# A weight transpose moved from the DMA queue to TensorE and VectorE, in a gated cross-attention and feed-forward block

## The chip, the cores and the metric

The kernel runs on one core of a Trainium2 chip. The metric is the device time of one execution in microseconds, lower is better; the time given is the median of three runs.

## The reference

The block takes x (8 batches of 100 rows, width 512), a context (8 batches of 722 rows) and weights. It has two halves, each added to x with a gate:

```
x = x + tanh(g_xattn) * xattn(ctx, ctx, layernorm(x))
x = x + tanh(g_ffn)   * ffn(layernorm(x))

xattn: kp = k Wk^T; vp = v Wv^T + bv; qp = q Wq^T + bq
       softmax(qp kp^T / sqrt(512)) vp Wo^T + bo
ffn:   h = bit_linear(x, w1)        # w1 is [2048, 512]
       h = silu(depthwise_conv1d(h, 3 taps along the rows))
       bit_linear(h, w2)            # w2 is [512, 2048]
bit_linear(x, w): x rounded to int8 by its row maximum,
       w rounded to -1, 0, 1 by scale = 1 / mean(|w|):
       clip(round(w * scale), -1, 1) / scale
```

Both products of the feed-forward contract over the last axis of the weight, so both weights, once they are ternary, are needed transposed. Computing the mean of |w| needs the whole weight first.

## The kernel before, in words

Everything stays in on-chip memory; work is ordered by one list of steps, made by `timeline()`. Each engine walks the same list and does its part of every step, so an engine's order is the list's order, and semaphores join the engines. Main steps are those of attention, batch by batch: `kt` (TensorE transposes a context tile into PSUM, ScalarE or VectorE copies it out), `scores`, `exp` (ScalarE), `norm` (VectorE), `pt` (transposes of the probabilities), `pv` (probabilities times context), `y` (output product), `xb` and `res` (residual, VectorE). Fill steps are all else: `wot`, `m2` and `bvo` (folding Wv, Wo and their biases), the preparation of w1 and w2, and then for each of three groups of batches (2, 3 and 3 of them) the second layernorm `ln2`, the feed-forward tiles `ff`, the quantisation `am1`, `am2`, `quant` and the second product `f2`. `weave()` (lines 87 to 102) puts fill steps between main steps; `FILL_CUTS` (line 69) says how many fill steps have been placed by the end of each batch, `LATENCY` (line 62) how many main steps must lie in front of some of them.

A weight comes in four chunks of 128 x 2048. SyncE loads a chunk into `wraw` (`load_w`, line 387), ScalarE sums its absolute values (`wsum`, line 779), TensorE and VectorE make the mean (`wmean`, lines 603 and 1012), ScalarE scales and rounds a chunk to int8 (`wi`, line 792), and POOL clips it to -1..1 and writes it as bf16 over the first half of the raw chunk (line 841; for w2 it also permutes it). SyncE then issues a DMA transpose of the chunk into `w1t` or `w2t` (`turn_w`, lines 391 to 398) and, after w1's, the load of w2's chunk into the same place. SyncE issues in its own order (lines 414 to 435), so context loads stand behind transposes there.

PSUM has eight banks: `tr0` and `tr1` for `kt`, two for `sc`, one each for `pvb` and `yb`, and `ff0`, `ff1` for the fill steps. `claim()` makes TensorE wait until the last reader of a bank is done before it writes there. The context has three buffers; context b is loaded when `pv` of batch b-3 is done. The transposed w1 is first read by `ff 0 0` (line 638), the transposed w2 by the first `f2` (line 662).

Of the kernel before, what the change touches and what calls it, by code (L numbers as in the profile page):

```python
# [17 lines left out]
BF16 = mybir.dt.bfloat16  # L18
I8 = mybir.dt.int8
ALU = mybir.AluOpType  # L20
# [3 lines left out]
P = 128  # L24
B, S, D = 8, 100, 512
T = 722
H = 2048
# [34 lines left out]
LATENCY = {"am2": 3, "xqt": 2, "xqt first": 3, "rbc": 1, "wmean": 4, "ff first": 0, "ln2": 8}  # L62
# [6 lines left out]
FILL_CUTS = [17, 22, 33, 50, 71, 88, 100, 116]  # L69
# [46 lines left out]
def timeline():  # L116


    def ff(g):
        return [("ff", g, j) for j in range(NJ + 3)]  # L120
# [32 lines left out]
    fill += [("wi", 0, 2), ("m2", 2), ("wi", 0, 3), ("m2", 3), ("bvo",)]  # L153
    fill += [("wsum", 1, c) for c in range(CHUNK)] + [("wmean", 1)] + [("wi", 1, c) for c in range(CHUNK)]
# [30 lines left out]
def build_kernel(nc, x, ctx_rows, g_xattn, g_ffn, wk, wv, bv, wq, bq, wo, bo, w1, conv_w, conv_b, w2, out):  # L185
    steps = timeline()
    stack = ExitStack()
    with stack:  # L188
# [42 lines left out]
        w1t = at(w1t_at, "w1t", [P, NJ * DK, P], BF16)  # L231
# [81 lines left out]
        def sem(name):  # L313
# [16 lines left out]
        xq_ps, bc_ps, wm_ps = (sem(n) for n in ("xq_ps", "bc_ps", "wm_ps"))  # L330
# [16 lines left out]
        wabs_ok, wtot_ok, winv_ok, wi_ok, wb_ok = (  # L347
            sem(n) for n in ("wabs_ok", "wtot_ok", "winv_ok", "wi_ok", "wb_ok"))

        w1t_ok, w2t_ok = [sem(f"w1t_ok{c}") for c in range(CHUNK)], sem("w2t_ok")  # L350
# [21 lines left out]
        def _(sp):  # L372
# [18 lines left out]
            def turn_w(m, c):  # L391

                sp.wait_ge(wb_ok, CHUNK * m + c + 1)
                src = wraw[:, c, :].bitcast(BF16)[:, 0:CW]
                if m == 0:
                    sp.dma_start_transpose(w1t[:, c * NJ:(c + 1) * NJ, :], src).then_inc(w1t_ok[c], 16)
                else:
                    sp.dma_start_transpose(w2t[:, :, c * P:(c + 1) * P], src).then_inc(w2t_ok, 16)

# [22 lines left out]
            for c in range(CHUNK):  # L422
                turn_w(0, c)
            for c in range(CHUNK):

                sp.wait_ge(w1t_ok[c], 16)
                load_w(1, c)
            sp.wait_ge(pv_ps, DK)
            load_ctx(NCTX)
            for c in range(CHUNK):  # L430
                turn_w(1, c)
            for b in range(NCTX + 1, B):
# [12 lines left out]
        def _(pe):  # L445
# [18 lines left out]
            for step in steps:  # L464
# [138 lines left out]
                elif kind == "wmean":  # L603
# [3 lines left out]
                    nc.tensor.matmul(ffb[1][:, 0:CHUNK], ones[:, :], wabs[:, m, :], start=True, stop=True).then_inc(wm_ps, 1)  # L607
                elif kind == "xqt":
# [18 lines left out]
                elif kind == "ff":  # L627
# [5 lines left out]
                    if j == 0:  # L633
                        pe.wait_ge(xqt_ok, GROUPS[g][1])
                        for c in range(CHUNK):
                            pe.wait_ge(w1t_ok[c], 16)
# [509 lines left out]
```

## Time and profile before

| | |
|---|---|
| median of 3 runs | 365.28 us (364.93 to 365.93) |
| the profiled execution | 365.93 us, span 364.1 us |
| TensorE matmul busy | 284.5 us (78%) |
| TensorE weight load busy | 202.1 us (56%) |
| VectorE busy | 201.2 us (55%) |
| ScalarE busy | 156.3 us (43%) |
| POOL busy | 107.0 us (29%) |
| mean granted TensorE clock | 0.872 |

The profile is of one execution. Busy time is a union of spans and counts no waiting; matmuls overlap each other in the pipeline, so their durations are longer than the distance between their starts. A line of a timeline merges neighbouring instructions of the same kind: start, length of the merged piece, engine, code line, operation, tiles, and how many. What stands in brackets is how long the engine was idle before it and what ended that.

### The profile page before, as it was taken

To read this page: it belongs to the slowest core of one execution; us is meant where nothing else is said; L and a number is where in the kernel's file an instruction comes from. 1 tells how busy PE (TensorE), PEld (TensorE's weight loads), DVE (VectorE), ACT (ScalarE), POOL (GpSimd) and SP (SyncE) were. 2 spreads that over 40 slices of the span, in tenths; PEclk is the share of its full clock that TensorE was granted. 3 is DMA by queue.
4 is the path that set the end of the run, shared out by engine and by line. 5 is a ranking of instruction groups with operands and counts; after the bars stand their busy time and mean duration, and the time that the engine had idled before them with its cause. 6 is when DMAs were issued, how large, how long until landed. Compare 5 with 4: busy or idle time off the path is not lost. (4 is left out here: it accounts for less than half of the span.)

```text
span 364.1 us, 4322 instructions
## 1 busy us (share of the span) xinstructions
PE 284.5 (78%) x1496; PEld 202.1 (56%) x1496; DVE 201.2 (55%) x426; ACT 156.3 (43%) x291; POOL 107.0 (29%) x132
## 2 busy tenths in 40 slices
PE   4944999989979989668799996778958575963284
PEld 2414899756537776538578784445826443531142
DVE  0085232330125137669677445679767854798592
ACT  3003137684367552488441324297631102967000
POOL 1007100024210981133226103053321902534090
PEclk9985599999998999957989997898989875887579
DMA  6999129906695259500421600000000000000002
GB/s 191 222 220 330 77 65 294 199 1 154 167 405 132 68 125 229 136 0 3 117 48 21 143 2 0 1 2 23 2 23 0 0 0 24 1 23 3 20 2 68
DMA packets 27952, 32.20 MB, mean 88 GB/s; under 512 B 17866, under 2 KB 17866, under 8 KB 26779
## 3 DMA queue, kind: packets, MB, share of 16 engines
q1 hardware_dynamic: 27930, 31.93, 32.9%
q8 instruction: 12, 0.20, 0.2%
q14 instruction: 10, 0.07, 0.1%
HBM read 26.09 MB, written 1.64 MB: 76 GB/s over the span
## 5 line engine op out<-in xcount | busy, mean ns | idle before, releaser
L861 POOL TENSOR_TENSOR z<-a,ab 128x300 f32<-128x300 f32 (+1 forms) x48 | 33.5, 698 | 77.3 <-DVE a L1076 77.3
L589 PE MATMUL pvb<-pt,ctx 120*128 120x100 f32 (+1 forms) x384 | 45.3, 275 | 1.8 <-ACT pt L743 1.8
L638 PE MATMUL ff<-xqt,w1t 128*128 128x300 bf16 (+1 forms) x192 | 35.4, 333 | 14.1 <-DVE u L1069 12.0
L589 PEld LDWEIGHTS pvb<-pt,ctx 120*128 120x128 f32 (+1 forms) x384 | 44.2, 191 | 3.8 <-issue 3.6
L568 PE MATMUL sc<-kt,qm 128*100 128x361 f32 x128 | 42.4, 480 | 0.0
L804 ACT ACTIVATE a<-u,convb,conv 128x300 f32<-128x300 f32 (+1 forms) x48 | 28.8, 600 | 18.6 <-DVE u L1069 18.6
L872 POOL TENSOR_SCALAR zq<-z_i 128x300 bf16<-128x300 int8 (+1 forms) x48 | 25.6, 558 | 34.9 <-DVE z_i L1114 34.9
L638 PEld LDWEIGHTS ff<-xqt,w1t 128*128 128x128 bf16 x192 | 19.9, 114 | 26.8 <-DVE u L1069 18.8
L549 PE MATMUL tr<-ident,ctx 120*128 120x120 f32 (+1 forms) x192 | 30.0, 281 | 3.9 <-ACT kt L722 3.2
L1076 DVE SCALAR_TENSOR_TENSOR a<-u,conv,a 128x297 f32<-128x297 f32 (+1 forms) x48 | 27.3, 569 | 7.9 <-ACT a L804 7.6
L549 PEld LDWEIGHTS tr<-ident,ctx 120*128 120x128 f32 (+1 forms) x192 | 24.7, 151 | 12.4 <-ACT kt L722 4.2
L977 DVE COPY kt<-tr 128x361 f32<-128x361 f32 x32 | 17.0, 531 | 26.0 <-PE tr L549 22.3
L568 PEld LDWEIGHTS sc<-kt,qm 128*100 128x100 f32 x128 | 20.9, 169 | 16.1 <-issue 1.8
L841 POOL TENSOR_SCALAR wraw<-w_i8a 128x2048 bf16<-128x2048 int8 x4 | 11.7, 2918 | 57.6 <-ACT w_i8a L792 57.6
L722 ACT ACTIVATE kt<-tr 128x361 f32<-128x361 f32 x32 | 15.0, 469 | 30.0 <-PE tr L549 30.0
L662 PE MATMUL yb<-w2t,zq 128*100 128x512 bf16 x96 | 25.1, 390 | 2.7 <-POOL zq L872 1.8
L1081 DVE TENSOR_REDUCE acc_q<-z 128x300 f32<-128x1200 f32 (+1 forms) x12 | 23.9, 1992 | 4.6 <-ACT z L812 4.6
L1114 DVE TENSOR_TENSOR z_i<-z,row_wide 128x300 int8<-128x300 f32 (+1 forms) x48 | 24.7, 578 | 0.1
L806 ACT ACTIVATE ab<-u,conv 128x300 f32<-128x300 f32 (+1 forms) x48 | 24.1, 503 | 0.0
L1069 DVE TENSOR_TENSOR u<-ff,row_wide 128x300 f32<-128x300 f32 (+1 forms) x48 | 20.4, 428 | 6.3 <-PE ff L638 6.0
L459 PE MATMUL yb<-m_h,pv_h 128*100 128x512 f32 x32 | 17.8, 556 | 5.7 <-DVE pv_l L997 4.2
L812 ACT ACTIVATE z<-z 128x300 f32<-128x300 f32 (+1 forms) x48 | 19.7, 412 | 3.6 <-POOL z L861 3.6
(156 smaller groups left out, 474.2 us busy)
## 6 DMA issues: line engine op xcount, KB each, us to landing
ctx<-in_ctx_dram SPq DMA_DIRECT2D x16, 720.0 KB
wraw<-in_L_ffn_w_dram SPq DMA_DIRECT2D x8, 1024.0 KB, 13.4
x_sb<-in_x_dram SPq DMA_DIRECT2D x2, 800.0 KB
out_dram<-x_sb SPq DMA_DIRECT2D x8, 200.0 KB
wq_sb<-in_L_xattn_Wq_dram SPq DMA_DIRECT2D x4, 256.0 KB, 4.3
wk_sb<-in_L_xattn_Wk_dram SPq DMA_DIRECT2D x4, 256.0 KB, 6.4
wv_sb<-in_L_xattn_Wv_dram SPq DMA_DIRECT2D x1, 1024.0 KB, 4.8
wo_sb<-in_L_xattn_Wo_dram SPq DMA_DIRECT2D x1, 1024.0 KB, 7.4
```

The source lines that it names most:

```text
L549: mm = nc.tensor.transpose(tr[bk][:, at0:at0 + r], cx[b % NCTX][0:r, i, k * P:(k + 1) * P], ident[0:r, 0:r])
L568: mm = nc.tensor.matmul(sc[0:S, c, 0:HALF], qm[:, k, b * S:(b + 1) * S], kt[:, k, c, :], start=(k == 0), stop=(k == DK - 1))
L589: mm = nc.tensor.matmul(pvb[:, k * S:(k + 1) * S], cx[b % NCTX][0:r, i, k * P:(k + 1) * P], pt[0:r, i, :], start=(i == 0), stop=(i == 5))
L638: mm = nc.tensor.matmul(ffb[j % 2][:, 0:w], w1t[:, j * DK + k, :], xqt[:, k, 0:w], start=(k == 0), stop=(k == DK - 1))
L662: mm = nc.tensor.matmul(f2_bank(g, b)[0][0:S, :], zq[:, j, i * S:(i + 1) * S], w2t[:, j, :], start=(j == 0), stop=(j == NJ - 1))
L804: nc.scalar.activation(a1[:, n % NBUF, 0:w], u[:, n % NBUF, 0:w], ACT.Identity, bias=convb[:, j:j + 1], scale=conv[:, j, 1:2]).then_inc(a1 ...
L806: nc.scalar.activation(ab[:, n % NBUF, 0:nb, 0:S], u[:, n % NBUF, 0:w].rearrange("p (b s) -> p b s", b=nb), ACT.Copy, scale=conv[:, j, 2:3 ...
L861: nc.gpsimd.tensor_tensor(z[:, j - 1, 0:w].rearrange("p (b s) -> p b s", b=nb), a1[:, n % NBUF, 0:w].rearrange("p (b s) -> p b s", b=nb), ...
L872: nc.gpsimd.tensor_scalar(zq[:, j, 0:w], z_i8[:, n % NI8, 0:w], 1.0, 0.0, ALU.mult, ALU.add).then_inc(hq_ok, 1)
L1076: nc.vector.scalar_tensor_tensor(a, v, conv[:, j - 1, 0:1], a, ALU.mult, ALU.add).then_inc(y1_ok, 1)
L1081: nc.vector.tensor_reduce(acc_q[:, q % 2, 0:w], z[:, q * QUAD:(q + 1) * QUAD, 0:w].rearrange("p j s -> p s j"), AX.X, ALU.max, apply_absol ...
L1114: nc.vector.tensor_tensor(z_i8[:, n % NI8, 0:w], z[:, j, 0:w], row_wide[:, 0:w], ALU.mult).then_inc(zi_ok, 1)
```

## The change

w1 and w2 are no longer transposed by DMA. For each chunk there are two new steps `wt`; in each TensorE makes eight bf16 transposes of 128 x 128 into one of the banks ff0 and ff1, and VectorE clips the 128 x 1024 result to -1..1 and copies it to `w1t` or `w2t`. POOL's step now only casts int8 to bf16, without clip and without permutation; for w2 TensorE reads every sixteenth column instead. `w1t` is laid out by contraction block first. The fill list gets 16 more steps, `FILL_CUTS` is moved up by 11 to 18, and SyncE's order has w2's chunk c loaded once both `wt` of w1's chunk c are done, then the contexts. VectorE's wait for w2 ahead of `ff 0 0` is gone.

```diff
-LATENCY = {"am2": 3, "xqt": 2, "xqt first": 3, "rbc": 1, "wmean": 4, "ff first": 0, "ln2": 8}
+LATENCY = {"am2": 3, "xqt": 2, "xqt first": 3, "rbc": 1, "wmean": 4, "wt": 0, "ff first": 0, "ln2": 8}
-FILL_CUTS = [17, 22, 33, 50, 71, 88, 100, 116]
+FILL_CUTS = [28, 36, 50, 67, 88, 105, 117, 134]
...
+    def wprep(m):
+        return [("wt", m, 0, 0), ("wt", m, 0, 1), ("wi", m, 2), ("wt", m, 1, 0),
+                ("wt", m, 1, 1), ("wi", m, 3), ("wt", m, 2, 0), ("wt", m, 2, 1), ("wt", m, 3, 0), ("wt", m, 3, 1)]
...
-    fill += [("wi", 0, 2), ("m2", 2), ("wi", 0, 3), ("m2", 3), ("bvo",)]
-    fill += [("wsum", 1, c) for c in range(CHUNK)] + [("wmean", 1)] + [("wi", 1, c) for c in range(CHUNK)]
+    fill += wprep(0)[:5] + [("m2", 2)] + wprep(0)[5:6] + [("m2", 3), ("bvo",)] + wprep(0)[6:]
+    fill += [("wsum", 1, c) for c in range(CHUNK)] + [("wmean", 1), ("wi", 1, 0), ("wi", 1, 1)] + wprep(1)
...
-            def turn_w(m, c):
-
-                sp.wait_ge(wb_ok, CHUNK * m + c + 1)
-                src = wraw[:, c, :].bitcast(BF16)[:, 0:CW]
-                if m == 0:
-                    sp.dma_start_transpose(w1t[:, c * NJ:(c + 1) * NJ, :], src).then_inc(w1t_ok[c], 16)
-                else:
-                    sp.dma_start_transpose(w2t[:, :, c * P:(c + 1) * P], src).then_inc(w2t_ok, 16)
...
             for c in range(CHUNK):
-                turn_w(0, c)
-            for c in range(CHUNK):
-
-                sp.wait_ge(w1t_ok[c], 16)
+
+                sp.wait_ge(wt_ps, 2 * (c + 1))
                 load_w(1, c)
-            sp.wait_ge(pv_ps, DK)
-            load_ctx(NCTX)
-            for c in range(CHUNK):
-                turn_w(1, c)
-            for b in range(NCTX + 1, B):
+            for b in range(NCTX, B):
...
+                elif kind == "wt":
+                    _, m, c, hf = step
+                    pe.wait_ge(wb_ok, CHUNK * m + c + 1)
+                    raw = wraw[:, c, :].bitcast(BF16)
+                    claim(f"ff{hf}", wt_ok, 2 * (CHUNK * m + c) + hf + 1)
+                    dst = ffb[hf][:, :].bitcast(BF16)
+                    if m == 0:
+                        for k in range(DK):
+                            for jj in range(2):
+                                j = 2 * hf + jj
+                                o = (k * 2 + jj) * P
+                                mm = nc.tensor.transpose(dst[:, o:o + P], raw[:, j * D + k * P:j * D + (k + 1) * P],
+                                                         ident_bf[:, :])
+                    else:
+                        for jj in range(8):
+                            j = 8 * hf + jj
+                            mm = nc.tensor.transpose(dst[:, jj * P:(jj + 1) * P], raw[:, j:H:NJ], ident_bf[:, :])
+                    mm.then_inc(wt_ps, 1)
...
-                        for c in range(CHUNK):
-                            pe.wait_ge(w1t_ok[c], 16)
+                        pe.wait_ge(wt_ok, 2 * CHUNK)
                     for k in range(DK):
-                        mm = nc.tensor.matmul(ffb[j % 2][:, 0:w], w1t[:, j * DK + k, :], xqt[:, k, 0:w],
+                        mm = nc.tensor.matmul(ffb[j % 2][:, 0:w], w1t[:, k, j * P:(j + 1) * P], xqt[:, k, 0:w],
...
-                    pe.wait_ge(w2t_ok, 16 * CHUNK)
+                    pe.wait_ge(wt_ok, 4 * CHUNK)
...
-                    dst, src = wraw[:, c, :].bitcast(BF16)[:, 0:CW], w_i8[c % 2][:, :]
-                    if m == 1:
-
-                        dst = dst.rearrange("p (j q) -> p j q", j=NJ)
-                        src = src.rearrange("p (q j) -> p j q", j=NJ)
-                    nc.gpsimd.tensor_scalar(dst, src, 1.0, -1.0, ALU.min, ALU.max).then_inc(wb_ok, 1)
+                    nc.gpsimd.tensor_scalar(wraw[:, c, :].bitcast(BF16)[:, 0:CW], w_i8[c % 2][:, :], 1.0, 0.0,
+                                            ALU.mult, ALU.add).then_inc(wb_ok, 1)
...
+                elif kind == "wt":
+                    _, m, c, hf = step
+                    dve.wait_ge(wt_ps, 2 * (CHUNK * m + c) + hf + 1)
+                    src = ffb[hf][:, :].bitcast(BF16)
+
+                    if m == 0:
+                        j0 = 4 * c + 2 * hf
+                        nc.vector.tensor_scalar(w1t[:, :, j0 * P:(j0 + 2) * P], src.rearrange("p (k x) -> p k x", k=DK),
+                                                1.0, -1.0, ALU.min, ALU.max).then_inc(wt_ok, 1)
+                    else:
+                        nc.vector.tensor_scalar(w2t[:, 8 * hf:8 * hf + 8, c * P:(c + 1) * P],
+                                                src.rearrange("p (j x) -> p j x", j=8),
+                                                1.0, -1.0, ALU.min, ALU.max).then_inc(wt_ok, 1)
...
-                        dve.wait_ge(w2t_ok, 16 * CHUNK)
```

The step list around the change, before:

```
kt 1 0 | kt 1 1 | wot 0 | exp 0 | wot 1 | kt 1 2 | wot 2 | kt 1 3 | wot 3 | norm 0 | kt 1 4 | kt 1 5 | pt 0
wmean 0 | wi 0 0 | m2 0 | wi 0 1 | kt 1 6 | kt 1 7 | m2 1 | pv 0 0 | wi 0 2 | pv 0 1 | m2 2 | pv 0 2 | wi 0 3
pv 0 3 | m2 3 | scores 1 0 | bvo | scores 1 1 | wsum 1 0 | scores 1 2 | wsum 1 1 | scores 1 3 | wsum 1 2
kt 2 0 | kt 2 1 | exp 1 | y 0 0 | kt 2 2 | wsum 1 3 | y 0 1 | kt 2 3 | norm 1 | y 0 2 | kt 2 4 | wmean 1
y 0 3 | kt 2 5 | xb 0 | res 0 | pt 1 | wi 1 0 | ...
```

and with the change:

```
kt 1 0 | wot 0 | kt 1 1 | wot 1 | exp 0 | wot 2 | wot 3 | kt 1 2 | kt 1 3 | norm 0 | kt 1 4
wmean 0 | wi 0 0 | m2 0 | wi 0 1 | m2 1 | wt 0 0 0 | kt 1 5 | wt 0 0 1 | pt 0 | wi 0 2 | wt 0 1 0 | kt 1 6
wt 0 1 1 | kt 1 7 | m2 2 | wi 0 3 | pv 0 0 | m2 3 | pv 0 1 | bvo | wt 0 2 0 | pv 0 2 | wt 0 2 1 | pv 0 3
wt 0 3 0 | wt 0 3 1 | scores 1 0 | wsum 1 0 | scores 1 1 | wsum 1 1 | wsum 1 2 | scores 1 2 | wsum 1 3
scores 1 3 | kt 2 0 | kt 2 1 | exp 1 | y 0 0 | wmean 1 | kt 2 2 | wi 1 0 | y 0 1 | kt 2 3 | norm 1 | wi 1 1
y 0 2 | kt 2 4 | wt 1 0 0 | y 0 3 | kt 2 5 | xb 0 | wt 1 0 1 | res 0 | pt 1 | wi 1 2 | ...
```

## Rows read from the trace of the kernel before

**Rows 1.** Busy time by stretch: PE, PEld, DVE, ACT, POOL; granted clock, DMA share, GB/s.

```profile
80.00:100.00 20.00, 20.00 (x90) 12.11 (x89) 3.78 (x6) 8.92 (x9) 6.77 (x4) 1.00 0.58 143
100.00:120.00 20.00, 17.58 (x95) 12.27 (x94) 7.84 (x18) 14.61 (x18) 3.24 (x2) 0.91 0.73 247
...
110.00:115.00 5.00, 5.00 (x25) 3.76 (x24) 1.97 (x8) 2.83 (x6) 0.00 (x0) 0.66 0.90 202
```

**Rows 2.** TensorE's waits, 60 to 160 us: total us, times, longest us.

```profile
PE tr L549 <- ACT kt L722: 3.2, 2, 2.2
PE ff L521 <- ACT wot L704: 1.7, 1, 1.7
...
PE tr L549 <- DMA ctx<-in_ctx_dram: 0.6, 1, 0.6
PE yb L614 <- POOL x_q L848: 0.6, 1, 0.6
```

**Rows 3.** SyncE's queue in order of time: start, us, what it issued.

```profile
81.12 15.16 SPq L396 DMA_TRANSPOSE w1t<-wraw  x4
...
121.98 14.31 SPq L398 DMA_TRANSPOSE w2t<-wraw  x4
136.34 1.14 SPq L378 DMA_DIRECT2D ctx<-in_ctx_dram  x2
```

**Rows 4.** TensorE in order of time, behind its waits.

```profile
74.42 0.75 PE L521 MATMUL ff<-ident,wo_sb 128*128 128x128 f32 x4 [1.69 <-ACT wot L704]
...
145.09 0.34 PE L614 MATMUL yb<-ident_bf,x_q 100*128 100x100 bf16 x4 [0.56 <-POOL x_q L848]
146.01 0.81 PE L549 MATMUL tr<-ident,ctx 120*128 120x120 f32 x6 [0.58 <-DMA ctx<-in_ctx_dram]
...
154.30 0.85 PE L638 MATMUL ff<-xqt,w1t 128*128 128x200 bf16 x8 [0.64 <-ACT xqt L767]
```

**Rows 5.** The bf16 transposes of xqt: duration ns min/median/max, first and last start.

```profile
L614 PEld LDWEIGHTS yb<-ident_bf,x_q x32: 95/98/148, 145.1 to 306.2; 100*128 100x128 bf16 x32
L614 PE MATMUL yb<-ident_bf,x_q x32: 204/208/286, 145.1 to 306.3; 100*128 100x100 bf16 x32
```

**Rows 6.** TensorE in order of time: f32 transposes, m2, and pv twice.

```profile
69.70 0.79 PE L549 MATMUL tr<-ident,ctx 120*128 120x120 f32 x6
70.33 1.13 PE L521 MATMUL ff<-ident,wo_sb 128*128 128x128 f32 x8
...
76.36 3.68 PE L530 MATMUL ff<-wot,wv_sb 128*128 128x512 f32 x8
...
134.09 5.57 PE L589 MATMUL pvb<-pt,ctx 120*128 120x100 f32 x48 [0.29 <-ACT pt L743]
...
192.40 5.57 PE L589 MATMUL pvb<-pt,ctx 120*128 120x100 f32 x48
```

**Rows 7.** VectorE by line and shape: busy us, mean ns; idle before.

```profile
L1052 DVE COPY row_wide<-yb 128x200 f32<-128x200 f32 x1 | 0.4, 355 | 0.0
...
L977 DVE COPY kt<-tr 128x361 f32<-128x361 f32 x17 | 9.1, 533 | 15.4 <-PE tr L549 11.8 <-issue 3.5
L990 DVE TENSOR_SCALAR probs<-probs,einv 100x722 f32<-100x722 f32 x4 | 2.4, 598 | 0.1
```

**Rows 8.** ScalarE in order of time: wsum, exp, wi.

```profile
63.07 1.91 ACT L779 ACTIVATE w_i8a<-wraw 128x2048 int8<-128x2048 f32 x1
64.87 0.20 ACT L779 ACTIVATION_READ_ACCUMULATOR w_i8a<-wraw 128x1 f32 x1
...
71.63 1.28 ACT L730 ACT_TABLE_LOAD   x1
72.93 0.86 ACT L730 ACTIVATE probs<-sc,nmax 100x722 f32<-100x722 f32 x1
...
77.11 2.00 ACT L792 ACTIVATE w_i8a<-wraw,winv 128x2048 int8<-128x2048 f32 x1
```

**Rows 9.** POOL's casts in order of time: the first of w1, the first of w2.

```profile
79.20 1.89 POOL L841 TENSOR_SCALAR wraw<-w_i8a 128x2048 bf16<-128x2048 int8 x1 [41.58 <-ACT w_i8a L792]
...
118.03 3.92 POOL L841 TENSOR_SCALAR wraw<-w_i8a 128x2048 bf16<-128x2048 int8 x1 [13.88 <-ACT w_i8a L792]
```

More of the change, by code:

```diff
@@ L230, in build_kernel @@
         w2t_at = region(NJ * D * 2)
-        w1t = at(w1t_at, "w1t", [P, NJ * DK, P], BF16)
+        w1t = at(w1t_at, "w1t", [P, DK, H], BF16)
         w2t = at(w2t_at, "w2t", [P, NJ, D], BF16)
@@ L329, in build_kernel @@
         kt_ps, sc_ps, pt_ps, pv_ps, y_ps = (sem(n) for n in ("kt_ps", "sc_ps", "pt_ps", "pv_ps", "y_ps"))
-        xq_ps, bc_ps, wm_ps = (sem(n) for n in ("xq_ps", "bc_ps", "wm_ps"))
+        xq_ps, bc_ps, wm_ps, wt_ps = (sem(n) for n in ("xq_ps", "bc_ps", "wm_ps", "wt_ps"))
         ff_ps, am_ps, f2_ps = (sem(n) for n in ("ff_ps", "am_ps", "f2_ps"))
@@ L346, in build_kernel @@
         xi_ok, xq_ok, xqt_ok, bcast_ok, diag_ok = (sem(n) for n in ("xi_ok", "xq_ok", "xqt_ok", "bcast_ok", "diag_ok"))
-        wabs_ok, wtot_ok, winv_ok, wi_ok, wb_ok = (
-            sem(n) for n in ("wabs_ok", "wtot_ok", "winv_ok", "wi_ok", "wb_ok"))
-        w1t_ok, w2t_ok = [sem(f"w1t_ok{c}") for c in range(CHUNK)], sem("w2t_ok")
+        wabs_ok, wtot_ok, winv_ok, wi_ok, wb_ok, wt_ok = (
+            sem(n) for n in ("wabs_ok", "wtot_ok", "winv_ok", "wi_ok", "wb_ok", "wt_ok"))
         u_ok, a1_ok, ab_ok, y1_ok, pre_ok, z_ok, acc_q_ok, acc_ok = (
```

## The prediction, made before the changed kernel had run

> **What bounds the kernel now.** I read four views. First the busy time by stretch: TensorE is busy 20.00 of 20 us from 80 to 100, at a granted clock of 1.00, and 17.58 from 100 to 120; VectorE has 3.78 and 7.84 us of work there, ScalarE 8.92 and 14.61 [rows 1]. The reader is to see that TensorE sets the pace and VectorE is mostly idle. The chain of waits reaches back only to 313 us, so for this stretch I went to TensorE's own waits: between 60 and 160 us they are few, the largest 2.2 and 1.0 on a kt drain of ScalarE (3.2 together), 1.7 on a wot drain, 0.6 on POOL's x_q and 0.6 on a context load [rows 2]. None names w1t or w2t. Third, SyncE: it issues the transposes from 81.12 and from 121.98 us, and only one row shows harm, the context load issued at 136.34 behind the second set, for which TensorE waits 0.58 us at 146.01 [rows 3, 4]. The first user of w1t starts at 154.30 [rows 4], 58 us after SyncE was done with w1. So the eight transposes cost the end of the kernel 0.6 us. Fourth, the durations of what resembles the new work [rows 5 to 9].
>
> After 160 us the step list stays the same but for a one-place shift of pt, kt, pv and scores among the ff and quant steps. Nothing there is tied to absolute time, so a delay at 146 us moves the end by as much.
>
> **The change, part by part.** The times below are where the trace of before puts the same step; the sum is made against its execution, 365.93 us (span 364.1 and 1.8 around it).
>
> Eight DMA transposes go. They give back the 0.6 us: context 4 is then issued as soon as pv 1 is done. Did their traffic slow TensorE? The 48 matmuls of pv take 5.57 us at 134 us, beside DMA, and 5.57 at 192 us [rows 6], so no.
>
> 128 bf16 transposes of 128x128 come onto TensorE. The nearest row is the xqt transpose, bf16, 100 columns moved: four in 0.34 us with 204 to 208 ns each, so one starts every (0.34-0.208)/3 = 44 ns, 0.44 ns a column, and the weight load (98 ns) is hidden [rows 4, 5]. At 128 columns that is 56 ns; 128 x 56 = 7.2 us, 0.45 us for each of the 16 wt steps. The upper bound is a weight load not overlapped, for the strided reads of w2 above all: 0.098-0.056 = 0.04 us each, 2.7 us on 64. The strided f32 loads of wot, which read every fourth element, do without it: eight transposes in 1.13 us, 141 ns each, against six of kt in 0.79, 132 ns each, unstrided and of 120 columns [rows 6]. I take 7.2; lower bound 128 x 44 ns = 5.6.
>
> This is work on the pacing engine in a stretch where nothing covers it. The Trainium skill (TensorE: Matmul & The Clock Gate, Part 4: PE-mode transpose) gives about 275 ns for such a transpose inside a kernel, and calls most of it access latency. Were that the spacing, the sum would be 128 x 0.275 = 35 us, an estimate by that page; the trace shows durations of that kind (208 ns) but starts 44 ns apart, so the price by the trace is the 7.2.
>
> 16 drains 128x1024 bf16 from PSUM come onto VectorE. Copies from PSUM take 355 ns for 200 f32 elements and 533 for 361 [rows 7], 1.11 ns an element with 0.13 us fixed; 1024 give 1.27 us. I walk with 1.2, some 19 us in all. From SBUF 722 f32 elements take 598 ns [rows 7]; with the same fixed part that is 0.65 ns an element, and a packed bf16 source at that rate would cost 0.8. I take the slower, since the copies read PSUM as the drains will, and keep 0.8 as the other end. VectorE has the room; what counts is who waits for a bank. The Trainium skill (VectorE: DVE Perf Modes, the perf-mode tier table) allows a PSUM source up to twice the plain rate, which speaks for the faster figure; the trace of before has no bf16 read of PSUM on VectorE to test it.
>
> POOL's casts of w2 go from 3.92 to 1.89 us, as those of w1 [rows 9], 8 us of POOL. POOL paces nothing here; its gain is already in the walk below, where wt waits for it.
>
> **The walk.** I laid the new order of steps out from 70 us on, with durations from the rows and 0.1 us or so for each hand-over, and noted each wait of TensorE that is new.
> (a) exp 0 moves behind wot 1 and ahead of wot 2 and 3 on ScalarE. kt 1 4 then waits for kt 1 2's drain behind the table load (1.28), exp (0.86 and its read) and two wot drains, until 75.8 [rows 8]; before, the stall ended at 74.42 and wot 3, kt 1 4, kt 1 5 and pt 0 came ahead of m2 0 at 76.36 [rows 4, 6]. m2 0 still starts at 76.4, but kt 1 5 and pt 0 (0.9 us) are not yet done: +0.9.
> (b) m2 0 and m2 1 (8 matmuls in 3.68, so some 3.4 for each set in a row [rows 6]) end at 83.2. wt 0 0 0 finds its chunk ready (POOL ends near 81). wt 0 0 1 needs bank ff1, whose readers are ScalarE's m2_h and VectorE's m2_l of m2 1, 512 elements each, 1.3 us together by the slope above: until 84.7, a wait of 0.7.
> (c) The next three claims (wt 0 1 0, wt 0 1 1, m2 2) come faster than 1.2-us drains: 0.1+0.9+0.4 = 1.4.
> (d) wt 0 2 0 claims ff0 straight behind bvo, whose drain is 512 elements from PSUM, 0.7 by the slope, and two hand-overs: 1.0.
> (e) Chunks 2 and 3 of w2 are now loaded only behind wt 0 2 and wt 0 3. ScalarE's four wsum (1.91 and a read of 0.2, 2.1 us each [rows 8]) run from 108.4 to 116.7; wmean 1 and kt 2 2 wait for that, 2.3 us, in place of the 2.2 at 109.3 [rows 2]: +0.1.
> (f) wmean 1 at 116.9, exp 1, kt 2 2, then wi 1 0 (2.00 [rows 8]) from 118.6 and POOL's cast (1.89 [rows 9]) to 122.5; TensorE is at wt 1 0 0 by 119.7: +2.8, if it runs at full clock. Before, the clock was 0.66 from 110 to 115 [rows 1], right behind the 2.2-us wait: 3.4 us at the lower of its two levels (1.2 GHz), where TensorE does half, so up to 1.7 us lost. That loss falls again here, but inside the wait for the cast, so net +1.1.
> (g) wt 1 1 to wt 1 3: 0.2 at wt 1 3 0, 0.4 at kt 3 5 and 0.5 at pt 2, because norm 2 is queued on VectorE behind two drains. The 1.0 us wait on a kt drain (the smaller of the two in [rows 2]) goes, as wi 1 3 has left its place: 1.1 against 1.0, taken as 0.
> Sum: 7.2+0.9+0.7+1.4+1.0+0.1+1.1 = 12.4, less 0.6 for the context load = 11.8, so 377.7 by the profiled execution. The median shown is 365.28, 0.65 less; so I forecast 377.1 us (+3.2%).
>
> Queued behind the new waits: for wb_ok, wt_ok and the ff claims, everything of TensorE, that is y, kt and pt of the attention chain. On SyncE, w2's loads now wait for wt_ps (wait 0 1: 88 us, wait 0 3: 108 us) and context 3 behind them; it is wanted at about 138 us, 29 us later, so that stays hidden.
>
> **Rivals.**
> Packed drain: 16 drains at about 0.8. Then the waits for banks in (c) and most of (g) go, 1.4+0.8: 374.9. For it, the SBUF row; against it, no PSUM row is that fast.
> Dearer TensorE: strided weight loads not hidden (+2.7), or the new waits bring two more stretches at the lower clock, up to 1.7 each. Either gives about 380. For it, the clock fell after the 2.2-us wait but not after the 1.7-us one, and there are now three waits above 2 us; against it, the strided rows of wot [rows 6].
> The waits absorb it (the other side): TensorE idles about 6.1 us in five waits between 72 and 146 us (1.7, 2.2, 1.0, 0.6, 0.6 [rows 2]) and loses 1.7 at the lower clock. If the wt steps fill exactly those holes: 7.2-6.1-1.7 = -0.6, so 364.7. It decides at wt 1 0 0: faster only if wi 1 0 and its cast finish before TensorE gets there, and if m2's banks are free in (b) to (d). Against it, 80 to 100 us has no hole at all and takes four of the sixteen steps, 1.8 us that nothing can absorb, and the holes hang on ScalarE, whose work has not shrunk.
> Half absorbed: some holes fill and the drains never block, +4 us: 369.3.
> That the change doesn't do what it says: the transposes could turn out to be spaced by their full 208 ns. Then 128 x 0.208 = 27 us, 20 more than the 7.2: 397. Rows 4 exclude it for one shape.
>
> **How the numbers follow.** Forecast (374 to 379.5) 0.45; packed drain 0.24; dearer TensorE 0.14; absorbed 0.12; half absorbed 0.04; full spacing 0.01. The range leaves out absorbed, half absorbed, full spacing and little of the dearer end: 371 to 382. A change under 0.3% (1.1 us) can't be told from none in this kernel's runs. Absorbed splits into faster 0.08, same 0.03 and slower 0.01; the rest is slower: 0.89.
>
> **What would show each step.** TensorE's transposes of raw at about 56 ns spacing, 16 groups of 0.45 to 0.6 us; a drain of 1.2 us (0.8 in the rival); a wait of TensorE on POOL's wraw of some 2 us near 120 us, and on VectorE's drains of about 1 us in (b) to (d); kt 4 0 without a wait on a context DMA; pv 2, which started at 134.09, at about 146.5. The prediction is wrong if pv 2 starts before 140, or if the stretch behind it shrinks by as much as the front grew.

## The result, and the profile after

The changed kernel takes 380.04 us (median of 4 runs, 377.44 to 380.42), against 365.49 us (364.93 to 365.93, 4 runs): slower, at a ratio of 1.0357, interval 1.0303 to 1.0411. The ratios leave out slow executions, those over 1.5% above the fastest of their kernel; this one is the mean of 20 of the changed kernel's 23 executions, most of them made beside the experiments (378.50), over that of the four of the kernel before (365.46). The two medians alone would give 1.040. The forecast was 377.1, range 371 to 382. So it holds in sign and in range. The median lies just outside the likeliest case's own interval (374 to 379.5), the mean of the 20 inside it. By its steps, as the profile below shows them, the result is two rivals at once, the packed drain and the dearer TensorE, whose errors partly cancel.

The profiled execution has a span of 377.6 us, 13.5 more than before, at a mean granted clock of 0.864. The 23 executions run from 375.5 us at 0.894 to 381.6 at 0.861, so this is one of those at a low clock. The page's first part (busy time of each engine, share of the span, instructions):

```profile
span 377.6 us, 4595 instructions
PE 299.4 (79%) x1624; PEld 216.1 (57%) x1624; DVE 213.1 (56%) x442; ACT 156.3 (41%) x291; POOL 99.7 (26%) x132
```

TensorE in order of time, the lines that answer to [rows 2, 4, 6], in brackets its idle time before and who ended it:

```profile
75.30 0.53 PE L536 MATMUL tr<-ident,ctx 120*128 120x120 f32 x3 [2.23 <-ACT kt L726]
...
75.81 8.81 PE L517 MATMUL ff<-wot,wv_sb 128*128 128x512 f32 x16
84.46 0.61 PE L606 MATMUL ff<-ident_bf,wraw 128*128 128x128 bf16 x8
84.91 0.48 PE L536 MATMUL tr<-ident,ctx 120*128 120x120 f32 x3
...
86.13 0.61 PE L606 MATMUL ff<-ident_bf,wraw 128*128 128x128 bf16 x8 [0.74 <-DVE m_l L957]
...
103.76 0.61 PE L606 MATMUL ff<-ident_bf,wraw 128*128 128x128 bf16 x8 [0.94 <-DVE brow L962]
...
117.79 0.56 PE L594 MATMUL ff<-wabs,ones 128*128 128x4 f32 x2 [3.12 <-ACT w_i8a L783]
...
123.49 1.07 PE L611 MATMUL ff<-ident_bf,wraw 128*128 128x128 bf16 x8 [0.67 <-POOL wraw L840]
124.31 0.73 PE L446 MATMUL yb<-m_h,pv_h 128*100 128x512 f32 x1
...
140.41 0.66 PE L611 MATMUL ff<-ident_bf,wraw 128*128 128x128 bf16 x8
140.91 0.79 PE L536 MATMUL tr<-ident,ctx 120*128 120x120 f32 x6
...
148.87 5.57 PE L576 MATMUL pvb<-pt,ctx 120*128 120x100 f32 x48 [0.29 <-ACT pt L747]
...
160.05 0.81 PE L536 MATMUL tr<-ident,ctx 120*128 120x120 f32 x6
```

The reader is to see four things. m2 0 starts at 75.81, where it was at 76.36: nothing has happened yet. pv 2 starts at 148.87, where it was at 134.09: 14.8 us in 73 us of kernel. kt 4 0 at 160.05 has no DMA wait any more and is 14.0 late, and the last f2 product is 13.2 late (360.24 against 347.00): behind the stretch less than 1 us more is gained or lost. And a group of eight transposes shows as 0.61 us, but the next instruction starts 0.45 us after it (84.46 to 84.91): 0.45 is what it costs.

The new operations by line (duration in ns, minimum/median/maximum, first and last start):

```profile
L606 PEld LDWEIGHTS ff<-ident_bf,wraw x64: 95/98/123, 84.0 to 108.2; 128*128 128x128 bf16 x64
L606 PE MATMUL ff<-ident_bf,wraw x64: 216/219/222, 84.5 to 108.2; 128*128 128x128 bf16 x64
...
L611 PEld LDWEIGHTS ff<-ident_bf,wraw x64: 140/150/168, 123.5 to 144.8; 128*128 128x128 bf16 x64
L611 PE MATMUL ff<-ident_bf,wraw x64: 218/227/322, 123.5 to 144.8; 128*128 128x128 bf16 x64
...
L1032 DVE TENSOR_SCALAR w1t<-ff x8: 680/686/693, 85.9 to 109.2; 128x1024 bf16<-128x1024 bf16 x8
...
L1035 DVE TENSOR_SCALAR w2t<-ff x8: 680/692/693, 124.6 to 145.1; 128x1024 bf16<-128x1024 bf16 x8
```

A drain takes 0.69 us, not 1.2. The weights of w2, read with a stride of 16 elements, load in 150 ns where those of w1 take 98.

Busy time in two stretches (PE, PEld, DVE, ACT, POOL; granted clock, DMA share, GB/s):

```profile
76.00:84.00 8.00, 8.00 (x15) 3.32 (x15) 1.21 (x5) 4.83 (x4) 2.10 (x2) 0.79 0.00 0
...
117.00:128.00 11.00, 9.54 (x46) 7.71 (x47) 5.19 (x11) 6.46 (x9) 5.29 (x3) 0.53 0.20 45
```

TensorE ran at the lower of its two levels (1.2 GHz) from 76.6 to 80.0 us, behind its wait of 2.23 us, and from 117.5 to 127.7, from the end of its wait of 3.12 on; before, only from 110.8 to 114.2 in this part, behind the wait of 2.2 [rows 1, 2]. That is 13.6 us at half rate against 3.4. Behind the stretch both kernels have the same amount, in the first 31 us (141 to 172 before, 155 to 186 now) 13.6 us each.

Put together from these rows, the 14.8 us at pv 2 are: transposes 8.3 (w1's eight groups 3.57; w2's eight 4.75, of which about 0.65 because two of them fell into the half-rate stretch); kt 1 4 waiting until 75.3 with work left over, 0.35; the half-rate stretch at 76.6, (80.0-76.6)/2 = 1.7; the wait on m_l 0.74 and on brow 0.94; 3.12 in place of 2.16 at wmean 1, 0.96; the wait on POOL 0.67; the longer half-rate stretch, (10.2-3.4)/2 = 3.4 less the 0.65 already counted, some 2.7; less the kt wait of 1.08 that is gone. Sum 15.3, against 14.8 measured. This is an account by rows of one execution; the experiments test its parts, and one of them shows that the waits and half-rate stretches around 117 us come out otherwise in another execution.

### The profile page after: what moved, and what is told of

It is laid out like the page before. It is cut to its first block and busy times, and to the rows that moved or that the text cites. A ratio compares the mean times of both kernels' runs of the same rounds, so it can differ in the third digit from the quotient of the medians.

```text
span 377.6 us, 4595 instructions
## 1 busy us (share of the span) xinstructions
PE 299.4 (79%) x1624; PEld 216.1 (57%) x1624; DVE 213.1 (56%) x442; ACT 156.3 (41%) x291; POOL 99.7 (26%) x132
## 5 line engine op out<-in xcount | busy, mean ns | idle before, releaser
L576 PE MATMUL pvb<-pt,ctx 120*128 120x100 f32 (+1 forms) x384 | 50.8, 294 | 1.8 <-ACT pt L747 1.8
L576 PEld LDWEIGHTS pvb<-pt,ctx 120*128 120x128 f32 (+1 forms) x384 | 49.4, 209 | 3.6 <-issue 3.5
L536 PE MATMUL tr<-ident,ctx 120*128 120x120 f32 (+1 forms) x192 | 31.0, 285 | 2.6 <-ACT kt L726 2.2
L840 POOL TENSOR_SCALAR wraw<-w_i8a 128x2048 bf16<-128x2048 int8 x4 | 7.6, 1901 | 75.9 <-ACT w_i8a L796 75.9
L757 ACT ACTIVATE pv_h<-pvb 128x400 fp32r<-128x400 f32 x8 | 4.0, 499 | 41.4 <-PE pvb L576 41.4
```

Of the source, the lines that this page charges most:

```text
L536: mm = nc.tensor.transpose(tr[bk][:, at0:at0 + r], cx[b % NCTX][0:r, i, k * P:(k + 1) * P], ident[0:r, 0:r])
L576: mm = nc.tensor.matmul(pvb[:, k * S:(k + 1) * S], cx[b % NCTX][0:r, i, k * P:(k + 1) * P], pt[0:r, i, :], start=(i == 0), stop=(i == 5))
```

## Experiments

Each ratio is against runs of the kernel before made on the same chip in the same sitting. Three sittings, on three chips; in the first the kernel before itself spread from 362.66 to 370.97, so there I lean on the profiles more than on medians. The kernel before was some 1 us slower in these sittings than in the four runs under the 1.0357; over its 37 executions in all the ratios together (mean 366.55) the changed kernel stands at 1.033, so a ratio below can be set beside 1.0357 only to within 0.3%. "The stretch" below is the time from m2 0 to the first xqt transpose in the profiled execution: 68.73 us before, 84.06 with the change.

**The new order alone, transposes by DMA as before.** The step list, FILL_CUTS and claims of the change, both weights turned by DMA; the wt steps stand in the list and do nothing.

```
+BY_PE = ()
...
+                elif kind == "wt" and step[1] not in BY_PE:
+                    pass
```

> The new order of steps alone: the list, FILL_CUTS and claims of the changed kernel, but both weights transposed by DMA as before, and nothing in the wt steps. My theory (TensorE pays for its own transposes and their waits, the order costs little): 366 to 368 us, that is 0 to 3 over before, from exp 0 moved ahead of two wot (0.4) and perhaps a stretch at the lower clock (up to 1.7). Rival (the loss comes from the order, the new waits of TensorE on ScalarE above all): 371 us or more, half of the loss or over.

Measured: median 371.67 (365.54 to 376.48, 10 runs) against 367.67 (13 runs); stretch 78.67, 9.9 more. The ratio, 1.0016 (0.9947 to 1.0085), says the same as before. But it rests on four of ten: three took 365.5 to 366.0, one 368.5, the other six 371.5 to 376.5, and the profile is of one of those six (372.26). The mean of all ten is 3.0 us above that of the kernel before (370.6 against 367.6), as much as my theory allows; the stretch of the profiled one is much longer, and its trace shows why. Whether the shortest executions have the same collision no profile shows. VectorE, POOL and TensorE of this kernel in order of time:

```profile
114.20 4.11 DVE L1016 TENSOR_SCALAR probs<-probs,einv 100x722 f32<-100x722 f32 x1
118.24 0.52 DVE L1003 COPY kt<-tr 128x361 f32<-128x361 f32 x1
```

```profile
114.06 3.85 POOL L867 TENSOR_SCALAR wraw<-w_i8a 128x2048 bf16<-128x2048 int8 x1 [21.52 <-ACT w_i8a L816]
117.88 4.22 POOL L867 TENSOR_SCALAR wraw<-w_i8b 128x2048 bf16<-128x2048 int8 x1
```

```profile
118.46 0.53 PE L580 MATMUL sc<-ident,probs 100*120 100x100 f32 x4 [2.74 <-DVE probs L1016]
...
120.12 10.03 PE L593 MATMUL pvb<-pt,ctx 120*128 120x100 f32 x48 [0.29 <-ACT pt L767]
```

Norm 1, which takes 0.60 us [rows 7], takes 4.11 here. It starts 0.14 us behind POOL's cast and ends 0.4 us after that cast's end; the next cast is 0.37 us longer than the first. TensorE waits 2.74 us for it. The copy of kt from PSUM right behind it runs beside the second cast and takes its usual 0.52. xm does the same 11 us later (2.26 for 0.49). So the new order, with the old cast, sets these beside a POOL instruction for whose end they stand still. In the kernel before, xm ran at 117.00, ahead of the first cast at 118.03 [rows 9], and the next norm at 129.97, in the one gap between two casts (129.72 to 130.74).

The larger part of this execution's loss is the clock. From 120 us on, behind the wait on norm 1, TensorE is at half rate for 10.2 us, so pv 1 takes 10.03 us in place of 5.57 and the stretch loses some 5 us.

**w1 alone on TensorE** (w2 by DMA, its cast permuted).

```
+BY_PE = (0,)
```

> Only w1 is transposed by TensorE, w2 by DMA as before, order as changed. Theory: w1's eight wt steps take 8 x 0.45 = 3.6, the waits on m_l and brow 1.7, and the last loads of w2 come late, which with the four sums costs about 1 and a longer stretch at the lower clock up to 3; 372 to 375 us, over half of the loss. Rival (each transpose costs the same wherever it lies): half of the loss, 372.5, and w2 alone the same.

Measured: 378.70 (375.63 to 381.3, 4 runs), ratio 1.0324 (1.0147 to 1.05); stretch 82.44. Half of the transposes, nearly the whole loss: not additive, and for the same reason. VectorE, in order of time:

```profile
127.87 0.75 DVE L1027 SCALAR_TENSOR_TENSOR x_sb<-yb,gates,x_sb 100x512 f32<-100x512 f32 x1 [8.16 <-POOL x_sb L853]
...
129.60 6.04 DVE L1032 TENSOR_SCALAR xm<-x_sb,mv 100x512 f32<-100x512 f32 x1
```

xm takes 0.49 us elsewhere. Here it stands through two of POOL's casts. It also starts late: VectorE had waited 8.16 us for POOL's part of xb, which stood behind the two casts before these. POOL, the second of the two:

```profile
131.53 3.82 POOL L864 TENSOR_SCALAR wraw<-w_i8b 128x2048 bf16<-128x2048 int8 x1
```

xm ends at 135.64, 0.3 us after that cast. A kt drain is queued behind it, and TensorE pays with its largest wait of all kernels here:

```profile
137.07 2.70 PE L570 MATMUL sc<-kt,qm 128*100 128x361 f32 x4 [6.21 <-DVE kt L1000]
```

This execution also tests the clock. TensorE waits 2.23 us ahead of m2 0 as in the changed kernel, and 2.98 at wmean 1, and behind neither does the clock fall; it is 1.00 until the wait of 6.21:

```profile
74.68 0.53 PE L551 MATMUL tr<-ident,ctx 120*128 120x120 f32 x3 [2.23 <-ACT kt L743]
...
75.20 7.11 PE L532 MATMUL ff<-wot,wv_sb 128*128 128x512 f32 x16
```

**w2 alone on TensorE** (w1 by DMA; the plain cast).

```
+BY_PE = (1,)
```

> Only w2 is transposed by TensorE, w1 by DMA as before, order as changed. Theory: eight wt steps of 0.5 to 0.55 us, 4.2, the wait for POOL's cast 0.7 to 2, less the 0.6 wait for context 4 and the 1.0 wait on a kt drain: 369 to 372. Rival as for w1 alone: 372.5.

Measured: 371.84 (370.03 to 373.3, 4 runs), ratio 1.0162 (1.0051 to 1.0272); stretch 78.01. Norm and xm take their 0.60 and 0.49 us here. The half-rate stretch behind the wait of 2.23 is here too (m2 0 and m2 1 take 8.81 us), so it isn't w1's transposes that bring it. The changed kernel's stretch is 6.05 longer: w1's eight groups 3.6, the wait on brow 0.9, the wait for the sums 0.5 longer, 3.4 us more at half rate (1.7), the wait on POOL 0.8 shorter, 5.9 in all.

**Every transpose twice.** Prices TensorE's share directly.

```
-                        for k in range(DK):
+                        for k in (*range(DK), *range(DK)):
...
-                        for jj in range(8):
+                        for jj in (*range(8), *range(8)):
```

> The changed kernel with every weight transpose made twice (256 instead of 128), everything else the same. Theory (TensorE's time in this stretch lies on the path in full): 0.45 to 0.55 us more for each wt step, 8 us more than the changed kernel, 387 us. Rival (the waits for ScalarE, POOL and bank readers set the time and TensorE has slack around the wt steps): 3 us more or less, up to 382.

Measured: 383.84 (382.99 to 387.27, 4 runs), ratio 1.0515 (1.0353 to 1.0677); stretch 88.31, 4.25 more than the changed kernel's. Between the two theories. A group of 16 costs 0.89 us for w1, so the spacing of 56 ns holds; but the full 8 us did not arrive. TensorE's waits (total us, times, longest us):

```profile
PE ff L611 <- POOL wraw L840: 2.5, 1, 2.5
...
PE ff L594 <- ACT w_i8a L783: 1.2, 1, 1.2
```

The wait for ScalarE's sums has shrunk from 3.1 to 1.2 us: TensorE comes later and the sums hardly do, so part of the added work fills that hole. The stretch at half rate is 3.4 us in place of 10.2, which gives back another 3.4; the wait on POOL is 1.9 longer. 8.0 - 1.9 - 3.4 + 1.9 is 4.6, against 4.25 measured. So the price of a transpose is its spacing, and what surrounds it decides how much of that arrives.

**Every drain twice.** Tests the packed drain and whether any drain paces TensorE.

```
+                    link(nc.vector.tensor_scalar(tgt, src.rearrange("p (j x) -> p j x", j=DK if m == 0 else 8),
+                                                 1.0, -1.0, ALU.min, ALU.max))
```

> The changed kernel with each wt drain made twice on VectorE, the second behind the first, so that a bank is free only after about 1.45 us in place of 0.69. This is the drain that the prediction walked with (1.2) and a little more. Theory: the waits of steps (c) and (g) of the prediction, absent now, come back: 2 to 3.5 us more than the changed kernel, about 382. Rival (VectorE is off the path whatever a drain takes): no change, within 1 us of it.

Measured: 379.62 (378.11 to 381.68, 4 runs), ratio 1.0352 (1.0288 to 1.0415), against the changed kernel's 1.0357. The total stands still, but the stretch is 85.45, 1.4 more. At 1.4 us for a pair, somewhat over my 1.2 for one, TensorE's waits on drains are back:

```profile
PE ff L594 <- ACT w_i8a L783: 1.7, 1, 1.7
...
PE ff L606 <- DVE w1t L1036: 1.0, 2, 0.8
```

With four more of 0.3 (at m2 2, wt 1 3 0, and on the kt copy and norm 2 queued behind two drains) they are 2.1 us, and read from start to start 3.4, at the places that steps (c) and (g) of the prediction name. The wait for the sums falls from 3.1 to 1.7 and takes 1.4 of it back, and the half-rate stretches are 6.8 us in place of 10.2. Two executions at a mean granted clock of 0.895 took 378.1 and 379.2 us; two of the changed kernel at 0.894 took 375.5. So a drain of 0.69 us costs TensorE nothing, but one twice as long does reach its path; the shorter wait for the sums takes part of it back, and the higher clock of these executions goes with the total's standing still. The total alone fits the rival, the path fits the theory.

**w2's weights read without a stride.** w2's rows come out in another order.

```
-                            mm = nc.tensor.transpose(dst[:, jj * P:(jj + 1) * P], raw[:, j:H:NJ], ident_bf[:, :])
+                            mm = nc.tensor.transpose(dst[:, jj * P:(jj + 1) * P], raw[:, j * P:(j + 1) * P], ident_bf[:, :])
```

> The changed kernel, but w2's transposes read 128 neighbouring columns in place of every sixteenth (w2t then holds another permutation of w2, so the output is another). In the changed kernel a strided weight load takes 150 ns and a plain one 98, and a group of eight takes 0.50 to 0.55 us in place of 0.45. Theory (the stride shows): 8 groups x 0.07 = 0.6 us less than the changed kernel. Rival (the weight load is hidden, other work sets the spacing): no difference.

Measured: 377.31 (372.96 to 382.24, 4 runs), ratio 1.0241 (1.0164 to 1.0318); stretch 80.5. The line's weight loads:

```profile
L611 PEld LDWEIGHTS ff<-ident_bf,wraw x64: 95/98/147, 120.0 to 140.1; 128*128 128x128 bf16 x64
```

98 ns where the strided read takes 150, and a group at full clock costs 0.42 to 0.46 us where it took 0.47 to 0.56: some 0.5 us over eight groups. The total moved more, but its profile has 3.4 us at half rate against 10.2, and the 10.2 began ahead of the first strided read, so that has nothing to do with the stride; the total decides nothing here, the row does.

Up to wt 1 0 0 this kernel runs what the changed one runs, so its profile is a second look at the same program, and there it goes another way:

```profile
114.69 0.35 PE L594 MATMUL ff<-wabs,ones 128*128 128x4 f32 x2 [1.73 <-ACT w_i8a L783]
...
120.04 0.62 PE L611 MATMUL ff<-ident_bf,wraw 128*128 128x128 bf16 x8 [2.53 <-POOL wraw L840]
```

ScalarE's four sums run back to back, no load is late, TensorE waits 1.73 us for them in place of 3.12, the clock does not fall behind that, and TensorE waits 2.53 us for POOL's cast in place of 0.67. The 3.4 us at half rate come only behind that wait.

**w2 loaded earlier in the kernel before.** SyncE issues each chunk's load as soon as its own transpose has landed, and not after all four transposes.

```
+            turn_w(0, 0)
             for c in range(CHUNK):
-                turn_w(0, c)
-            for c in range(CHUNK):
+                if c + 1 < CHUNK:
+                    turn_w(0, c + 1)
```

> The kernel before, with one change on SyncE: w2's chunk c is loaded as soon as w1's chunk c has been transposed, between the DMA transposes, not after all four. In the kernel before ScalarE waits 5.1+0.4+0.4 us for these loads from 97 to 107 us, and TensorE behind it 2.2 us at 107, after which the clock is at 1.2 GHz for 3.4 us. Theory (that wait is the DMA's): the 2.2 us go and up to 1.7 with them, 361.5 to 363.5. Rival (ScalarE's two passes and the transposes set it anyway, as the sums stand behind scores in the list): no change, 365.5.

Measured: 363.13 (362.19 to 364.9, 4 runs), ratio 0.9899 (0.9852 to 0.9947); stretch 65.79, 2.9 less. SyncE's queue and then TensorE's wait for kt:

```profile
81.22 5.05 SPq L396 DMA_TRANSPOSE w1t<-wraw  x2
86.32 0.59 SPq L389 DMA_DIRECT2D wraw<-in_L_ffn_w_dram  x1
88.72 3.62 SPq L396 DMA_TRANSPOSE w1t<-wraw  x1
```

```profile
PE tr L550 <- ACT kt L723: 1.1, 1, 1.1
```

The first load leaves 10 us earlier than in [rows 3]. The wait of 2.2 us is gone and so is the half-rate stretch behind it; a wait of 0.86 for the fourth sum, at wmean 1, has come. 2.2 - 0.9 + 1.7 is 3.0, at 2.9 measured. The change pushes this the wrong way: it makes these loads wait for TensorE's own transposes.

**The same, with context 4 loaded ahead of w2's DMA transposes.**

```
+            sp.wait_ge(pv_ps, 2 * DK)
+            load_ctx(NCTX + 1)
```

> The last one with context 4 loaded before the DMA transposes of w2 are issued in place of after them. TensorE waits 0.58 us for this load at 146 us. Theory: 0.6 us less than the last one, which would also be the whole price of the DMA transposes. Rival (another wait, on VectorE's row_wide or ScalarE's xqt, comes out in its place): no difference.

Measured: 362.95 (362.08 to 363.23, 4 runs), ratio 0.9885 (0.9846 to 0.9924). The DMA wait at kt 4 is gone; against the version above no difference can be told. It is the best version found, 1.1% under the kernel before and some 4% under the changed one (means 362.8 and 378.5 us).

**The new order with the plain cast of w2, turned by DMA.** Takes the standstill out of the first experiment; w2's rows come out in another order.

```
-                        if m == 1:
-                            dst = dst.rearrange("p (j q) -> p j q", j=NJ)
-                            src = src.rearrange("p (q j) -> p j q", j=NJ)
```

> The new order of steps with DMA transposes, as in order_only, but POOL's cast of w2 writes straight on, without the permutation (1.9 us in place of 3.9; w2t then holds w2 in another order, so the output is another). In order_only norm 1 on VectorE (0.60 us) took 4.11 beside POOL's first cast of w2 and ended just behind it, and xb 0 stands behind two casts. Theory (VectorE's fast SBUF op stands still while a POOL cast runs, and POOL's queue is on the path in the new order): norm 1 takes at most 2.3 us if it meets a cast, no wait of TensorE on norm of 2.7, and some 4 us less than order_only: about 367. Then the changed kernel's loss above this one, some 12 us, is that of TensorE's transposes. Rival (the collision and the cast don't matter, the order loses by ScalarE's sums): the same as order_only, 371 to 372.

Measured: 367.12 (363.26 to 370.08, 10 runs) against 366.60 (19 runs), ratio 0.997 (0.9932 to 1.0008); stretch 71.72. Norm 1 is normal again:

```profile
115.97 0.60 DVE L1013 TENSOR_SCALAR probs<-probs,einv 100x722 f32<-100x722 f32 x1
```

The order by itself costs 3 us of the stretch in this profile and nothing that shows in ten runs. Against the first experiment the stretch is 7.0 shorter: the wait of 2.74 on norm, and 4.6 for the half-rate stretch behind it. Over ten executions each the permuted cast costs less, 2.6 us (3.0 and 0.4 above the means of the kernel before). What separates this kernel from the changed one is TensorE's 128 transposes, the drains, and w2's loads hanging on them: 11 to 12 us by the means (367.2 and 378.5 us). About a third of that is where the steps stand, as the last experiment shows.

**The kernel before with the plain cast.** The same edit in the old order.

> The kernel before, with the same plain cast of w2 (the output is another). Theory: in the old order xb and norm lie clear of the casts, norm took 0.60 us at 130, and POOL is on no path: no change, within 1 us of the kernel before. Rival (POOL's long casts cost the kernel before as well): 2 us or more faster.

Measured: 366.34 (364.71 to 368.5, 10 runs), ratio 1.0001 (0.9977 to 1.0025); stretch 68.44. In the old order POOL's 8 us lie on no path, as the prediction's part on POOL's casts assumed. In the new order they can hurt, where VectorE's norm or xm meets them.

**wt 0 2 and wt 0 3 ahead of bvo, in the changed kernel.** One place in the list: TensorE turns w1 sooner, so w2 loads sooner.

```
-    fill += wprep(0)[:5] + [("m2", 2)] + wprep(0)[5:6] + [("m2", 3), ("bvo",)] + wprep(0)[6:]
+    fill += wprep(0)[:5] + [("m2", 2)] + wprep(0)[5:6] + [("m2", 3)] + wprep(0)[6:] + [("bvo",)]
```

> The changed kernel with the four last wt steps of w1 placed ahead of bvo in place of behind it. The 128 transposes stay. Theory (about a third of the loss is where the steps stand, not the transposes): the 0.9 us wait on brow goes, the last two chunks of w2 are loaded some 4 us earlier and the 1.5 us wait of ScalarE on that load goes, TensorE's wait at wmean 1 falls from 3.1 to about 1.6: 2 to 3 us less than the changed kernel, 377. Rival (the same waits come out elsewhere, as ScalarE's four sums start behind pv_h anyway): less than 1 us.

Measured: 374.14 (373.01 to 375.48, 4 runs), ratio 1.0212 (1.0179 to 1.0244); stretch 78.61, 5.45 less than the changed kernel's. TensorE:

```profile
116.31 0.72 PE L611 MATMUL ff<-ident_bf,wraw 128*128 128x128 bf16 x8 [2.58 <-POOL wraw L840]
...
141.38 5.57 PE L576 MATMUL pvb<-pt,ctx 120*128 120x100 f32 x48 [0.29 <-ACT pt L747]
```

The waits on brow (0.94) and on the sums (3.12) are gone, a wait of 2.58 on POOL's cast has come, and the half-rate stretch is 3.4 us. Of the 5.45 us, 3.4 are the shorter half-rate stretch and 2.1 the waits (0.94 + 3.12 + 0.67 - 2.58). More came back than expected: 4.3 us by the means (374.2 against 378.5). It isn't the clock's chance alone: executions at 0.879 and 0.880 took 373.2 and 373.0 us, the changed kernel's six at 0.881 and 0.882 took 376.3 to 378.4. So about a third of the loss (4.3 of 12 to 13 us) is not the transposes themselves but where they stand.

## Why the prediction came out as it did, step by step

**Transposes: 7.2 us predicted, 8.3 measured.** The spacing read off xqt (44 ns for 100 columns, so 56 ns for 128) holds to the nanosecond for w1: 0.45 us a group. The transposes twice, and w2's weights without a stride, confirm it as the price on the path. The Trainium skill's 275 ns for one (TensorE: Matmul & The Clock Gate, Part 4: PE-mode transpose) compares with 219 ns as a duration, and is not the spacing. For w2 the upper bound was nearer the truth than the value: the strided f32 rows of wot [rows 6] were the wrong neighbour for strided bf16 weights, which load in 150 ns and cost 0.47 to 0.56 a group at full clock.

**(a) Predicted 0.9, measured 0.35 in waits and order; the clock left out.** kt 1 4 waited as said (2.23 us, until 75.3). What I did not carry through was what follows such a wait: the clock fell behind this one at 76.6, and m2 0 and m2 1 took 8.81 us, where they take 7.11 at full clock (w1 alone on TensorE). In that run the clock stayed up behind the same wait, so the 1.7 us is a cost that some executions have and others not. The condition stood under the rival "dearer TensorE" (fell after 2.2, not after 1.7); the walk priced (a) without it.

**(b) 0.7 predicted, 0.74 measured. (d) 1.0 predicted, 0.94 measured.** Both on the bank's previous reader, as reasoned.

**(c) 1.4 predicted, 0 measured; (g) 1.1 of new waits predicted, 0 measured.** Both rest on the drain of 1.2 us, the term that was mis-sized: 0.69 measured for 1024 bf16 elements, below even the 0.8 of the rival. The slope came from f32 copies out of PSUM [rows 7], the wrong neighbour for a packed bf16 source. The Trainium skill's allowance for a PSUM source (VectorE: DVE Perf Modes, the perf-mode tier table) pointed to the right side, and the trace agrees: 0.69 us, where the f32 slope gives 1.27. The drain twice shows that the mechanism was right: at 1.4 us a pair the delays come back at the places named.

**(e) 0.1 predicted, 0.96 measured in this execution.** The mechanism was there: the sums wait for w2's loads, which wait for wt 0 2 and wt 0 3. In the walk the four sums ran back to back, and in the profile of the run without the stride they do, with a wait of 1.73 us at wmean 1 against the 2.3 predicted. Nor is the 0.96 the loads' alone: the new order with DMA transposes and the plain cast already has a wait of 3.02 there. Against that one the late load adds 1.0, and the two groups of wt 0 3, which stand where TensorE would wait, take 0.9 off. In the profile of the changed kernel they began as said (107.99, against 108.4), but the fourth waited 1.49 us for its chunk. ScalarE, the third and the fourth:

```profile
112.15 1.91 ACT L783 ACTIVATE w_i8a<-wraw 128x2048 int8<-128x2048 f32 x1
...
115.64 1.91 ACT L783 ACTIVATE w_i8a<-wraw 128x2048 int8<-128x2048 f32 x1 [1.49 <-DMA wraw<-in_L_ffn_w_dram]
```

**(f) A wait of 2.8 with 1.7 of clock hidden in it predicted; a wait of 0.67 and no hiding measured in this execution.** I put the half-rate stretch inside the wait for the cast. It lasted 10.2 us, TensorE worked through it at half rate, and just so reached wt 1 0 0 late enough to wait only 0.67. The cost appears as slow matmuls and not as a wait: 0.67 + 2.7 against net 1.1. Here the step failed in kind. In the run without the stride, the same program up to this point, the wait is as walked, 2.53, but its 3.4 us at half rate begin behind it. So the clock's loss was hidden in the wait in neither: net 2.5 there and 3.4 here, against 1.1. Why the clock fell for 10.2 us from 117.5 on in one execution, and in the other only later and for 3.4, stays open. The length of the wait does not settle it: the clock also stayed up behind 2.23 and 2.98 us with w1 alone on TensorE, and fell at 107 us with the drains twice, where TensorE had waited no longer than 0.94 us shortly before.

**Context 4: 0.6 back, as predicted.** The lag falls from 14.8 at pv 2 to 14.0 at kt 4 0.

**POOL's casts: no gain of their own, right for the old order** (ratio 1.0001), but the reason that made a shorter cast matter was missing from the prediction: beside the new order the long cast costs 7 us of the stretch in the profiled executions (78.67 against 71.72 us), 2.6 us by the means of ten.

Together: 12.4 forecast for pv 2. Off it go 2.5 for the drains (1.4 of (c), and the kt wait of 1.1 that (g) had set against new ones), 2.1 of (f)'s wait and 0.5 of (a)'s; on it come 6.1 of clock (1.7 behind (a), 1.7 that (f) took for hidden, 2.7 of longer stretch), 1.1 of transposes and 0.9 of (e). That is 15.3 by the rows, 14.8 measured. So 5.1 us of terms that were too large stand against 8.1 of terms that were too small, and that the total came within 3 us of the forecast is partly luck. The landmark pv 2 "at about 146.5" came at 148.87, and the condition for being wrong (before 140) did not occur. The rival "the waits absorb it" lost on the ground given: its holes hang on ScalarE and on loads, and one of them was longer in the profile after.

## What to carry to other kernels

Moving work from an idle queue onto the engine that sets the pace costs its spacing, less what falls into waits that the engine has anyway (1.9 of 8 us with the transposes twice); where it stands in the order can add to that (about a third of the loss here). Look first for what the old order keeps waiting for nothing (here two changes to SyncE's order gave 1.1%). In this kernel a wait above 2 us was followed by a half-rate stretch in some executions and not in others; so put it into the range as its own term, from none to the longest seen in the trace, and not inside the wait. Read the cost of a pipelined instruction from start to next start, and take the neighbour with the same element size and stride. Where two profiles run the same program, compare them before explaining either.

## What the hardware showed that I had not expected

VectorE's tensor_scalar from SBUF to SBUF stands still while a POOL tensor_scalar runs: 4.11 us for 0.60, 2.26 for 0.49, 6.04 for 0.49 across two casts, and in the changed kernel itself 2.15 for 0.60. VectorE and POOL of the changed kernel:

```profile
121.66 2.15 DVE L990 TENSOR_SCALAR probs<-probs,einv 100x722 f32<-100x722 f32 x1
```

```profile
121.53 1.90 POOL L840 TENSOR_SCALAR wraw<-w_i8a 128x2048 bf16<-128x2048 int8 x1 [24.75 <-ACT w_i8a L796]
123.42 2.15 POOL L840 TENSOR_SCALAR wraw<-w_i8b 128x2048 bf16<-128x2048 int8 x1
```

With every drain twice it is 2.24 for 0.60 and 2.16 for 0.49. In the cases shown it ends 0.3 to 0.4 us after a cast's end, and where the next cast follows at once behind a cast beside which it stood still, that one is 0.25 to 0.4 us longer (in the changed kernel, the first experiment). Copies from PSUM beside the same casts keep their 0.53 us. The Trainium skill (Advanced Engine Details and Errata, VectorE Performance Modes, Mode Summary) says that VectorE's second SBUF port is shared with GpSimd, so that its two-port modes and GpSimd instructions block each other; the traces agree, with these numbers. It also makes the lengths of such lines a poor price: the same instruction costs 0.5 or 6 us by what POOL does at that moment.

The changed kernel's own spread is wide, 375.5 to 381.6 us in 23 executions, and the mean granted clock spreads with it, 0.894 to 0.856. Stretches of one profile can therefore differ from medians by 2 or 3 us, as in several of the runs above.
